# Masks of the third and fifth attention phase made in the first phase and turned behind the first experts, with the bias cast on ScalarE

**Trace summary.** How to read it: one execution, slowest core, us unless ns; L and a number is a source line. 1 busy time by engine, 2 the same in 40 slices (tenths; PEclk the granted TensorE clock), 3 DMA queues, 4 the chain that set the end, 5 groups by cost and what they waited for, 6 DMA issues and landing times.

```text
span 2409.0 us, 61011 instructions
## 1 busy us (share of the span) xinstructions
PE 2044.6 (85%) x25782; PEld 1229.1 (51%) x25792; DVE 1304.9 (54%) x3229; ACT 967.2 (40%) x1580; POOL 429.9 (18%) x134
## 2 busy tenths in 40 slices
PE   4987988699899968754986999999999999899996
PEld 2335743345434433442333666666666666566665
DVE  5453145533433355423546766766666666677763
ACT  0332324221122212221333656556555655656653
POOL 0000000000000000022004333332342342343340
PEclk9897987789999978766897999999999999999998
DMA  8000100000000010021010000000000000000000
GB/s 233 1 1 27 36 9 1 19 19 27 9 1 1 1 36 1 1 79 27 7 53 1 2 29 21 3 29 12 13 28 12 13 29 12 13 29 11 13 2 11
DMA packets 45062, 52.24 MB, mean 22 GB/s; under 512 B 5248, under 2 KB 38992, under 8 KB 43776
## 3 DMA queue, kind: packets, MB, share of 16 engines
q1 hardware_dynamic: 43776, 46.32, 6.4%
q0 software_dynamic: 1024, 2.10, 0.3%
HBM read 44.67 MB, written 3.74 MB: 20 GB/s over the span
## 4 chain that ended last, share of the span: by engine, by line
PE 59%; DVE 19%; issue 10%; ACT 9%; SPq 1%; POOL 1%; DMA 0%; DVEq 0%; POOLq 0%; ACTq 0%
PE mixed L820 4%; PE double L1666 4%; PE single L1446 4%; ACT arena L1153 4%; PE double L710 4%; PE single L678 3%; PE double L1487 3%; PE double L727 3%; PE mixed L846 3%; PE mixed L1514 3%; PE single L1442 2%; PE double L1484 2%; DVE arena L962 2%; PE double L1482 2%; DVE arena L958 2%
## 5 line engine op out<-in xcount | busy, mean ns | idle before, releaser
L1235 POOL TENSOR_TENSOR arena<-arena 128x2048 f32<-128x2048 f32 x48 | 217.9, 4540 | 604.9 <-DVE arena L958 604.9
L1881 DVE TENSOR_REDUCE mx<-single 128x2 f32<-128x512 f32 (+1 forms) x320 | 207.7, 663 | 174.1 <-PE single L1446 171.6
L2163 ACT ACTIVATE arena<-double 128x1024 f32<-128x1024 f32 (+1 forms) x160 | 148.6, 982 | 311.1 <-PE double L1495 311.1
L678 PE MATMUL single<-arena 128*128 128x512 f32 x384 | 211.3, 631 | 7.1 <-issue 3.3
L1248 POOL DMA_INDIRECT slots_in<-arena x16 | 15.5, 971 | 1038.9 <-DVEq L2028 1034.3
L1153 ACT ACTIVATE arena<-double 32x1024 f32<-32x1024 f32 x192 | 194.5, 1013 | 4.6 <-PE double L772 0.8
L957 DVE TENSOR_TENSOR arena<-single,arena 128x512 f32<-128x512 f32 x192 | 132.0, 687 | 103.7 <-ACT arena L1123 101.0
L1239 POOL TENSOR_TENSOR arena<-arena 128x2048 f32<-128x2048 f32 x48 | 172.8, 3620 | 76.6 <-DVEq L969 76.6
L1446 PE MATMUL single<-arena 32*128 32x256 bf16 (+1 forms) x640 | 136.6, 300 | 9.5 <-DVE mx L1881 4.5
L820 PE MATMUL mixed<-arena 128*128 128x128 f32 x768 | 107.8, 301 | 39.0 <-DVE arena L995 39.0
L820 PEld LDWEIGHTS mixed<-arena 128*128 128x128 f32 x768 | 100.4, 206 | 61.2 <-issue 57.7
(11 more groups left out here) (291 smaller groups left out, 3628.0 us busy)
## 6 DMA issues: line engine op xcount, KB each, us to landing
arena<-in_w SPq DMA_DIRECT2D x32, 256.0 KB, 3.2
arena<-relb_line SPq DMA_DIRECT2D x2, 3072.0 KB, 21.7
arena<-in_l_wqkv SPq DMA_DIRECT2D x6, 1024.0 KB, 5.1
arena<-in_l_wqkv SPq DMA_DIRECT2D x6, 512.0 KB, 3.6
arena<-in_l_wo SPq DMA_DIRECT2D x6, 512.0 KB, 3.8
arena<-in_w SPq DMA_DIRECT2D x16, 176.0 KB
arena<-in_l_w SPq DMA_DIRECT2D x6, 384.0 KB, 3.1
arena<-in_cb SPq DMA_DIRECT2D x1, 2016.0 KB
```

The costliest lines, as they stand in the source:

```text
L678: mm(bank[k % 2], xsT[:, j * P:j * P + P], wqk[:, 512 * c:512 * c + 512], start=True, stop=True).then_inc(pj_psum, 1)
L1235: gp.tensor_tensor(t1[:, j, :], t1[:, j, :], t2[:, j, :], ALU.add).then_inc(pool_step, 1)
L1881: v.tensor_reduce(mx[:, qt, 2 * hp:2 * hp + 2], bank[i % 2].rearrange("p (h k) -> p h k", h=2)[:, :, seen_keys(p, qt)], AX.X, ALU.max).the ...
```

**Starting point.**

| what | value |
| --- | --- |
| time, median of 3 runs | 2405.41 us (2395.03 to 2411.57) |
| the profiled execution's own time | 2411.22 us |
| its span | 2409.0 us |
| granted TensorE clock, mean | 0.909 |
| TensorE matmul busy | 2044.6 us (85%) |
| VectorE busy | 1304.9 us (54%) |
| ScalarE busy | 967.2 us (40%) |
| GpSimd busy | 429.9 us (18%) |

**Reference program.**

```python
# first attention: causal and a mask per query
x = x + tanh(g_xattn[0]) * L0_xattn(layernorm(x), ctx, mask_BxS2, ...)
x = x + tanh(g_ffn[0])   * L0_ffn(layernorm(x), ...)            # experts
x = x + tanh(g_xattn[1]) * L1_xattn(layernorm(x), ctx, ctx, ...)  # no mask
x = x + tanh(g_ffn[1])   * L1_ffn(layernorm(x), ...)
# third attention: mask per key, and rel_bias by distance
scores = einsum('bqhd,bkhd->bhqk', q, k) + rel_bias[:, bucket(k_pos - q_pos)]
scores = where(mask_Bx1x1xS2, scores, -1e9)
...
x = x + tanh(g_ffn[2])   * L2_ffn(...)   # fourth attention and experts
# fifth attention: mask per query and key
logits = where(mask_BxSxS2[:, None], logits, -inf)
x = x + tanh(g_xattn[3]) * L3_xattn(...)
x = x + tanh(g_ffn[3])   * L3_ffn(...)   # six layers
```

**Modification.** At the start only the four tiles of mask 0 are made and turned. VectorE makes the other sixteen tiles of MS inside the first attention (A0), batch 0, behind the first four maxima of batch 1. TensorE turns their eight pairs behind the first experts (F0), and ScalarE copies them to MT there. The cast of the staged bias to BS moves from VectorE to ScalarE, ahead of ScalarE's work on the phases.

```diff
-        bs_ready = sem("bs_ready", "dve")
+        bs_ready = sem("bs_ready", "act")
...
 # TensorE
-            for k in range(3):
-                for b in range(B):
-                    n = 4 * k + b
-                    pe.wait_ge(masks_s, ONE + 3 * (b + 1))
-                    if n >= 2:
-                        pe.wait_ge(mt_ready, ONE + n - 1)
-                    else:
-                        pe.wait_ge(relb_sb, ONE + n + 1)
-                    for kt in range(TB):
-                        for qt in range(TB):
-                            last = nc.tensor.transpose(...)
-                    last.then_inc(mt_psum, 1)
-            pe.wait_ge(mt_ready, ONE + 12)
+            def turn_masks(n):
+                k, b = n // 4, n % 4
+                pe.wait_ge(masks_s, ONE + (b + 1 if k == 0 else 12))
+                if n >= 2:
+                    pe.wait_ge(mt_ready, ONE + n - 1)
+                else:
+                    pe.wait_ge(relb_sb, ONE + n + 1)
+                for kt in range(TB):
+                    for qt in range(TB):
+                        last = nc.tensor.transpose(Mb[n % 2][:, kt * S + qt * P:kt * S + qt * P + P],
+                                                   MS[:, k, b, qt, kt * P:kt * P + P], identb)
+                last.then_inc(mt_psum, 1)
+
+            for n in range(4):
+                turn_masks(n)
+            pe.wait_ge(mt_ready, ONE + 4)
...
                     experts(p)
+                if p == F0:
+                    for n in range(4, 12):
+                        turn_masks(n)
+                    pe.wait_ge(mt_ready, ONE + 12)
...
 # VectorE
-                    issue(v.tensor_scalar(MS[:, 1, b, j, :], km_i[:, b, :], -MASKED, MASKED, ALU.mult, ALU.add))
-                    issue(v.tensor_scalar(MS[:, 2, b, j, :], qk_i[:, b, j, :], -MASKED, MASKED, ALU.mult, ALU.add))
                 settle()
-                dve.sem_inc(masks_s, 3)
-            for n in range(12):
+                dve.sem_inc(masks_s, 1)
+            for n in range(4):
                 dve.wait_ge(mt_psum, ONE + n + 1)
-                v.tensor_copy(MT[:, n // 4, n % 4, :, :]..., Mb[n % 2][:, 0:2 * S]).then_inc(mt_ready, 1)
-            dve.wait_ge(relb_in, 16)
-            v.tensor_copy(BS, stage).then_inc(bs_ready, 1)
-            dve.wait_ge(bs_ready, ONE + 1)
+                v.tensor_copy(MT[:, 0, n, :, :]..., Mb[n % 2][:, 0:2 * S]).then_inc(mt_ready, 1)
+
+            def later_masks():
+                for b in range(B):
+                    for j in range(TB):
+                        issue(v.tensor_scalar(MS[:, 1, b, j, :], km_i[:, b, :], -MASKED, MASKED, ALU.mult, ALU.add))
+                        issue(v.tensor_scalar(MS[:, 2, b, j, :], qk_i[:, b, j, :], -MASKED, MASKED, ALU.mult, ALU.add))
+                settle()
+                dve.sem_inc(masks_s, 8)
...
                         maxima(p, b + 1, range(4))
+                    if p == A0 and b == 0:
+                        later_masks()
...
 # ScalarE
             act.sem_inc(h_done, 4)
+            act.wait_ge(relb_in, 16)
+            a_(BS, stage, ACT.Copy).then_inc(bs_ready, 1)
+            act.wait_ge(bs_ready, ONE + 1)
...
                     experts(p)
+                if p == F0:
+                    for n in range(4, 12):
+                        act.wait_ge(mt_psum, ONE + n + 1)
+                        a_(MT[:, n // 4, n % 4, :, :]..., Mb[n % 2][:, 0:2 * S], ACT.Copy).then_inc(mt_ready, 1)
```

More of the change, by code:

```diff
@@ L1384, in _ @@
                 nc.tensor.transpose(bank[n // 4][:, n % 4 * D:n % 4 * D + D], ctok[:, n, :], ident).then_inc(ctx_psum, 1)
-            for k in range(3):
-                for b in range(B):
-                    n = 4 * k + b
-                    pe.wait_ge(masks_s, ONE + 3 * (b + 1))
-                    if n >= 2:
-                        pe.wait_ge(mt_ready, ONE + n - 1)
-                    else:
-                        pe.wait_ge(relb_sb, ONE + n + 1)
-                    for kt in range(TB):
-                        for qt in range(TB):
-                            last = nc.tensor.transpose(Mb[n % 2][:, kt * S + qt * P:kt * S + qt * P + P],
-                                                       MS[:, k, b, qt, kt * P:kt * P + P], identb)
-                    last.then_inc(mt_psum, 1)
-            pe.wait_ge(mt_ready, ONE + 12)
+            def turn_masks(n):
[13 more added lines that the diff above has]
+            pe.wait_ge(mt_ready, ONE + 4)
             pe.wait_ge(ctx_ready, ONE + 2)
@@ L1833, in _ @@
                                           gt[:, 0, b * TB + j, 0:1], None, ALU.min))
-                    issue(v.tensor_scalar(MS[:, 1, b, j, :], km_i[:, b, :], -MASKED, MASKED, ALU.mult, ALU.add))
-                    issue(v.tensor_scalar(MS[:, 2, b, j, :], qk_i[:, b, j, :], -MASKED, MASKED, ALU.mult, ALU.add))
                 settle()
-                dve.sem_inc(masks_s, 3)
-            for n in range(12):
+                dve.sem_inc(masks_s, 1)
+            for n in range(4):
                 dve.wait_ge(mt_psum, ONE + n + 1)
-                v.tensor_copy(MT[:, n // 4, n % 4, :, :].rearrange("p t q -> p (t q)"), Mb[n % 2][:, 0:2 * S]).then_inc(mt_ready, 1)
-            dve.wait_ge(relb_in, 16)
-            v.tensor_copy(BS, stage).then_inc(bs_ready, 1)
-            dve.wait_ge(bs_ready, ONE + 1)
+                v.tensor_copy(MT[:, 0, n, :, :].rearrange("p t q -> p (t q)"), Mb[n % 2][:, 0:2 * S]).then_inc(mt_ready, 1)
+            def later_masks():
[5 more added lines that the diff above has]
+                dve.sem_inc(masks_s, 8)
             def prepare(p, b):
@@ L2232, in _ @@
                     experts(p)
+                if p == F0:
+                    for n in range(4, 12):
+                        act.wait_ge(mt_psum, ONE + n + 1)
+                        a_(MT[:, n // 4, n % 4, :, :].rearrange("p t q -> p (t q)"), Mb[n % 2][:, 0:2 * S], ACT.Copy).then_inc(mt_ready, 1)
             last_act(act)
```

**Effect.** The kernel needs nearly the same time, 0.43% more.

| | median | lowest to highest | runs |
| --- | --- | --- | --- |
| kernel before | 2402.15 us | 2388.96 to 2411.64 | 20 |
| changed kernel | 2411.17 us | 2399.89 to 2420.57 | 20 |

The ratio is 1.0043, with a 95% interval from 1.003 to 1.0057: 9.0 us between the medians. Runs of one kernel differ by more than that, so a single trace says little about the total: the profiled execution of the changed kernel took 2403.73 us, less than the profiled one before. What follows compares stretches whose instructions are the same, in several traces of each kind.

The account below looks back on a forecast made before the run. The prediction took the start to be held by the bias DMA at 45.45 us and ScalarE's cast behind it. Terms +1.5 + 1.3 + 0 = +2.8 us gave 2408 us, range 2397 to 2420 us.

Parts of the forecast that it names:

- the sum: Whole kernel: start +1.5 us, masks in the first attention +1.3 us, turns behind the first experts 0; +2.8 us, 0.1%.
- The wait for the cast: Start: ScalarE's copy of the first transposed tile waits for DMA and cast, until about 50.3 us, 1.5 us later.
- The sixteen mask operations: First attention: about 3.3 us of VectorE work behind the fourth maximum, about 2 us hidden, so 1.3 us, an estimate.
- Eight turns left the path: Start: eight turns and sixteen mask operations leave, some 7 to 8 us, but the gain becomes waiting for DMA and cast.
- The turns behind the first experts: Behind the first experts: eight turns take about 5.5 us where TensorE idles 6.48 us, so hidden: 0.
- The strongest rival: Second attention: the filled idle stretch keeps TensorE's clock up, winning a third of 33 us, to 2397 us; no separate chance.

Follow-up runs that it names:

- added turns: Kernel before, nothing taken away, with the eight turns of the third and fifth attention done a second time behind the first experts: 2410.20 us, ratio 1.0039.

**Why the range held and the loss was three times what the sum gave.**

The forecast was 2408 us, 2.8 us slower, within 1%. The kernels measured 9.0 us apart (1.0043, interval 1.003 to 1.0057): no change by the 1% bound, right in sign, but the sum held only a third of it. The range of 2397 to 2420 us was wide enough for a loss five times the one forecast, so that it held says little for the sum.

**The main cause is the two moves that touch the first attention: the bias cast on ScalarE, ahead of its first copy, and the sixteen mask operations of VectorE inside the attention.** With both put back and only the turns moved, the kernel took 2402.06 us against 2402.77 (1.0003, interval 0.9986 to 1.0021): no loss. In the traces the loss stands at the start of the first experts. Up to there three traces have the changed code and four have that of before, instruction for instruction (some of these kernels are edited further on). ScalarE's first copy of the first experts comes at 193.44, 197.51 and 197.25 us with the change, at 192.74, 190.91, 188.97 and 192.21 us without: 196.1 against 191.2 us in the mean, 4.9 us of the 9.0. Traces of the same code lie up to 4 us apart, but all three of the one kind lie behind all four of the other. These are the terms:

- *The wait for the cast, forecast 1.5 us: right as a wait.* The DMA of the bias lands at about 45 us whatever stands before it (44.5 to 45.7 us in the eleven traces), and the copy that starts the attention moved from 48.89 to 50.32 us, 1.4 us. The cast itself took 5.32 us and not the 4.9 us that the slope of two groups of ScalarE copies out of PSUM had given; the transfer landed 0.5 us earlier and hid it. By the Trainium skill, page "VectorE: DVE Perf Modes", section "The TRN2 errata — SBUF-src ops pay a fixed extra latency per instruction", such a ScalarE operation takes 224 cycles plus one per element at 1.2 GHz, an estimate of 5.31 us for 6144. The trace agrees with 5.32.
- *What the wait does to the clock: missing from the sum.* This is the term that was sized wrong. The forecast saw TensorE wait some 9 us and priced it at nothing beyond the wait. After 9.71 us of idling the first projections ran at a granted clock of 0.50, 1.22 us where the same pair takes 0.70, and the first maximum matmul came 2.4 us late, 1.0 us more than the copy. In the five traces with the cast on ScalarE the second batch's tile is copied at 71.45 to 73.50 us, 72.6 in the mean; in the four with the head of before at 68.47 to 70.37 us, 69.8 in the mean. That is 2.9 us for a term forecast at 1.5. The Trainium skill, page "TensorE: Matmul & The Clock Gate", section "Part 1: The HAM clock gate", says that an idle TensorE falls back to the lower of its two clock levels, and the granted clock of 0.50 behind the 9.71 us agrees.
- *The sixteen mask operations, forecast 1.3 us: near, but 2.2.* TensorE stood 1.53 us for the delayed maximum, and the point behind it moved by 1.6 us. By the first experts they had cost 2.2 us, as the table shows.

**How the two moves share the loss.** The kernels differ in where the cast and the sixteen mask operations stand. The first point is ScalarE's copy of the second batch's tile, which the masks inside the attention can't reach yet; the second stretch goes from there to its first copy of the first experts, and holds them. The columns give every trace. The granted clock in the second stretch was 0.90, in the three marked with * 0.93 or 0.94: those three are the short ones, and can't be compared with the others.

| cast on | sixteen masks | turns of the eight pairs | second batch's copy, us | from it to the first experts, us |
| --- | --- | --- | --- | --- |
| VectorE | at the start | at the start (before) | 70.37, 68.47, 70.27, 69.95 | 122.4, 122.4, 118.7*, 122.3 |
| ScalarE | at the start | at the start | 73.50 | 119.5* |
| VectorE | at the start | behind the experts | 68.43 | 122.4 |
| ScalarE | at the start | behind the experts | 71.45 | 122.4 |
| VectorE | in the attention | behind the experts | 69.37 | 124.6 |
| ScalarE | in the attention | behind the experts (changed) | 72.59, 72.87, 72.79 | 120.9*, 124.6, 124.5 |

At a clock of 0.90 the second stretch takes 122.3 or 122.4 us in five traces without the masks in it and 124.5 or 124.6 us in three with them: 2.2 us. At the second batch's copy the cast on ScalarE costs 3.5 us with the turns moved (72.4 against 68.9 us in the mean) and 3.7 us with the turns at the start (73.50 against 69.8), and the shortened head gives 0.9 us back (68.9 against 69.8). Together that is 3.5 - 0.9 + 2.2 = 4.8 us, beside the 4.9 us read directly. So the cast is the larger part.

The times agree with it, each less surely. The kernel before with the cast alone on ScalarE took 2405.40 us against 2400.91 (1.0017, interval 0.9998 to 1.0035). The changed kernel with the cast back on VectorE took 2405.58 us (1.002, interval 0.9999 to 1.004), with the masks back at the start 2407.30 (1.0029, interval 1.0005 to 1.0052), and the changed kernel beside them 2409.10: 3.5 us for the cast and 1.8 us for the masks.

**The head could not win what it was shortened by.** Eight turns left the path, as forecast, and TensorE's first transposes came 7.7 us earlier (40.67 against 48.41 us); the time became waiting for a DMA that lands at 45 us. Even without ScalarE's cast in the way, the first maximum matmul came only 3 us earlier (50.49 against 53.45 us), because VectorE casts from 45.41 to 48.77 us, and TensorE, idle for 6.97 us by then, ran the maxima at 0.61 us each instead of 0.39. At the second batch's copy 1.0 us of it was left against the first trace of before (69.37 against 70.37 us), 0.4 us against the mean of before.

**The turns behind the first experts, forecast as hidden: hidden, but not free of effect.** They take 5 us of an idle 6.48 us, as forecast, and the transposes behind them were 0.6 us late at most. The strongest rival said that a filled gap would keep the clock up in the second attention and win some 11 us. It won 2.5 us there (122.5 against 125.0 us; in one trace 7.3), and the second experts behind it gave 5 us back (204.4 to 204.9 us in five traces, 202.2 in one, against 195.9 to 199.0 in five traces with an unfilled gap). Over both phases that is 326.0 against 322.5 us in the mean of six and five traces.

**What stays open.** The two sums, 4.9 and 3.5 us, make 8.4 of the 9.0 us, but the second one isn't shown by a time: the kernel with only the turns moved has the longer phases and still ran level with before, which leaves room for some 4 us beside a head that is about 1 us shorter. Nor do the two kernels' own traces show the whole sum: the third attention starts at 658.74 and 670.37 us in the two of the changed kernel and at 662.55 and 658.20 us in the two of before, 4.2 us later in the mean. So some 4 us of the 9.0 have no place that a trace shows. Two kernels meant to settle it, one with 16 keep-busy matmuls more and one with 16 fewer, lost 10 to 16 us in the layers, far behind the edit, so they decide nothing about it by their times.

**What to carry to other kernels.**

When work is taken out of the head of a kernel, ask what ends the next wait: here a DMA that lands at 45 us did, and 7.7 us of saved turns bought next to nothing. A cast that waits for that DMA delays everything behind it on an in-order engine; here it stood ahead of the copy that starts the main work. Putting it behind that work is the next thing to try, and no run here did. Price a long wait of TensorE with the matmuls behind it at half clock. When you test with dummy matmuls, look first at the loops behind them: 16 matmuls more or less moved the layers by more than the effect in question.

**What the runs showed that was not expected.**

Sixteen matmuls more or less ahead of the layers made their 24 steps (six layers, four batches; TensorE runs twenty of them in a loop of five trips) 10 to 16 us longer (1146.4 and 1152.9 us against 1134.1 to 1137.5), with the same instructions in them and more time in which TensorE sat idle on issue. The kernels with added turns or with 32 keep-busy matmuls also fetched code in 209 pieces of the larger instruction queue, where before had 205 (page, part 3); but the kernel with 16 fewer, which lost most, had 205 too. By the Trainium skill, page "Runtime: NRT & Kernel Launch", section "Instruction fetch mechanics", code arrives in 16 KiB blocks, and a taken branch to a block that isn't held stalls the engine. That would fit loops that fetch in every trip, but no run here moved the code without also adding or removing work, so it isn't shown. Part of the longest case is clock: its mean over twelve runs was 0.9094, against 0.9145 in the runs of before.

The lengths of phases nearly repeat from kernel to kernel, the effect of the clock included: four different kernels with 1.4 us of idle time in the gap took 122.4 or 122.5 us and then 204.4 to 204.9 us for the next two phases. What they saved in the first of them was paid back, twice over, in the second.

Within one kernel the time follows the clock: over the 20 runs of the changed kernel it went from 2420.6 us at a mean of 0.905 to 2399.9 us at 0.917. Between kernels it need not: the second set of runs of the changed kernel is 8 us longer than the kernel before beside it, at a mean only 0.0007 lower. For the first set (mean 0.9117) the clocks of the kernel before aren't on record.
